# Layer matrices split in SBUF within each K stage, rings of four, local numbers as bytes

## The edit

The matrices of a layer are loaded, unsplit, in that layer's own K stage and split there into tiles that last until the end of the score stage; `w_d` in DRAM is gone. x, skip rows and x turned have rings of four. x and skip rows are loaded by GpSimd's queue, the first two matrices by SyncE's. The local destination numbers are stored as bytes (255 for none, -1 before) and have four buffers in place of two. In the first K stage the key tiles lie in the shared work area.

```diff
+XS = 4
+LOCALS = 4
+NONE = 255
@@ keys
-        x = ph.sb("x", [P, 2, C])
-        skip = None if first else ph.sb("skip", [P, 2, C])
+        x = ph.sb("x", [P, XS, C])
+        skip = None if first else ph.sb("skip", [P, XS, C])
-        xt = ph.sb("xt", [P, 2, 2, KC, P], F32R)
+        xt = ph.sb("xt", [P, XS, 2, KC, P], F32R)
-            matrices = [(l, n, m[l]) for l in range(LAYERS) for n, m in enumerate((k.Wk, k.Wq, k.Wv, k.Ws))]
-            split_at = [w_k, k.wq] + [split[i % 2] for i in range(2, len(matrices))]
+        matrices = (k.Wk, k.Wq, k.Wv, k.Ws)
+        raw = ph.sb("raw", [P, 2, KC, C])
+        split_at = (w_k, k.wq, k.w_v, k.w_skip)
             @block.sync
-                load(0)
-                if not first:
-                    for part in range(2):
-                        sp.dma_start(w_k[part][:]..., k.w_d[layer, 0, part]).then_inc(w_in, 16)
-                load(1)
+                for i in range(2):
+                    sp.dma_start(raw[:, i], matrices[i][layer].rearrange("(c p) n -> p c n", p=P)).then_inc(raw_in[i], 16)
...
             @block.gpsimd
-                        pool.wait_ge(w_lo, i + 1)
-                        for part in range(2):
-                            pool.dma_start(k.w_d[l, which, part], flat_w(split_at[i][part]).bitcast(F32)).then_inc(split_out[i % 2], 16)
...
+                for b in range(BLOCKS):
+                    u = b % XS
+                    if first:
+                        if b >= XS:
+                            pool.wait_ge(turned, b - XS + 1)
+                        pool.dma_start(x[:, u, :], k.x[b * P:(b + 1) * P, :]).then_inc(x_in[u], 16)
+                    else:
+                        if b >= XS:
+                            pool.wait_ge(x_ready, b - XS + 1)
+                        pool.dma_start(skip[:, u, :], k.skip_d[layer - 1][b * P:(b + 1) * P, :]).then_inc(x_in[u], 16)
+                    if b in (XS + 1, XS + 3):
+                        i = 2 + (b - XS) // 2
+                        pool.wait_ge(w_lo, i - 1)
+                        pool.dma_start(raw[:, i % 2], matrices[i][layer].rearrange("(c p) n -> p c n", p=P)).then_inc(raw_in[i], 16)
             @block.scalar
-                    if b >= 2:
-                        act.wait_ge(product, b - 1)
-                        act.wait_ge(xt_stored[u], 16 * (b // 2))
+                    if b >= XS:
+                        act.wait_ge(product, b - XS + 1)
+                        act.wait_ge(xt_stored[b % XS], 16 * (b // XS))
...
+                    if b in (10, 12):
+                        weight_high(b // 2 - 3)
             @block.vector
+                low_part(0)
+                weight_low(0)
...
+                    if b in (11, 13):
+                        weight_low((b - 1) // 2 - 3)
@@ score
-        local = ph.sb("local", [P, 2, PAIR], BF16)
+        local = ph.sb("local", [P, LOCALS, PAIR], U8)
-                        load_local(PAIRS * half + i + 2, i % 2)
+                        load_local(PAIRS * half + i + LOCALS, i)
-                for part in range(2):
-                    sp.dma_start(w_v[part][:]..., k.w_d[layer, 2, part]).then_inc(v_in, 16)
-                for part in range(2):
-                    sp.dma_start(w_skip[part][:]..., k.w_d[layer, 3, part]).then_inc(s_in, 16)
```

More of the change, by code:

```diff
@@ L24 @@
 F32R = mybir.dt.float32r
-BF16 = mybir.dt.bfloat16
+U8 = mybir.dt.uint8
 I32 = mybir.dt.int32
@@ L171, in build_step_tables @@
         key = ph.sb("key", [P, STEP_GROUPS, SE])
-        local16 = ph.sb("local16", [P, STEP_GROUPS, SE], BF16)
+        local8 = ph.sb("local8", [P, STEP_GROUPS, SE], U8)
         key_t = k.key_t[:].rearrange("p (s t) -> p s t", t=TPS)
@@ L198, in _ @@
                     sp.dma_start(k.local_d[g * P * SE:(g + 1) * P * SE].rearrange("(p e) -> p e", p=P),
-                                 local16[:, g, :]).then_inc(local_out, 16)
+                                 local8[:, g, :]).then_inc(local_out, 16)
                 sp.wait_ge(local_out, 16 * STEP_GROUPS)
@@ L285, in _ @@
                 link(v.tensor_tensor(inside[:], inside[:], inside_hi[:], ALU.mult))
-                for out, of in ((local, local), (key, sdst_f)):
-                    link(v.tensor_scalar(out[:], of[:], 1.0, None, ALU.add))
+                for out, of, none in ((local, local, NONE), (key, sdst_f, -1)):
+                    link(v.tensor_scalar(out[:], of[:], float(-none), None, ALU.add))
                     link(v.tensor_tensor(out[:], out[:], inside[:], ALU.mult))
-                    link(v.tensor_scalar(out[:], out[:], -1.0, None, ALU.add))
-                v.tensor_copy(local16[:], local[:]).then_inc(local_known, 1)
+                    link(v.tensor_scalar(out[:], out[:], float(none), None, ALU.add))
+                v.tensor_copy(local8[:], local[:]).then_inc(local_known, 1)
                 dve.wait_ge(turned, 1)
@@ L353, in keys @@
         out_ps = [ph.ps(f"out_ps{i}", [P, C]) for i in range(2)]
-        flat_xt = lambda u, part: xt[:, u, part].rearrange("p c n -> p (c n)")
+        flat_xt = lambda b, part: xt[:, b % XS, part].rearrange("p c n -> p (c n)")
+        matrices = (k.Wk, k.Wq, k.Wv, k.Ws)
+        raw = ph.sb("raw", [P, 2, KC, C])
+        split_at = (w_k, k.wq, k.w_v, k.w_skip)
         if first:
-            matrices = [(l, n, m[l]) for l in range(LAYERS) for n, m in enumerate((k.Wk, k.Wq, k.Wv, k.Ws))]
-            raw = ph.sb("raw", [P, 2, KC, C])
-            split = [[ph.sb(f"split{i}_{part}", [P, KC, C], F32R) for part in ("hi", "lo")] for i in range(2)]
-            split_at = [w_k, k.wq] + [split[i % 2] for i in range(2, len(matrices))]
-            flat_w = lambda t: t[:].rearrange("p c n -> p (c n)")
             key_t = k.key_t[:, 0:TILES].rearrange("p (c g) -> p g c", g=CT)
-            key8_all = ph.sb("key8", [P, SLOTS])
-            key8 = key8_all[:].rearrange("p (g c h) -> p g c h", g=CT, h=HEADS)
-            key_s = ph.sb("key_s", [P, SLOTS])
+            key8_all, key_s = k.work[:, 0:SLOTS], k.work[:, SLOTS:2 * SLOTS]
+            key8 = key8_all.rearrange("p (g c h) -> p g c h", g=CT, h=HEADS)
             fresh = ph.sb("fresh", [P, SLOTS + 1])
@@ L374, in keys @@
             ends_turned, marks, fresh_known, fresh_out = (ph.sem(n) for n in ("ends_turned", "marks", "fresh_known", "fresh_out"))
[L375 to L379, removed]
+        raw_in = [ph.sem(f"raw_in{i}") for i in range(len(matrices))]
+        w_hi, w_lo = ph.sem("w_hi"), ph.sem("w_lo")
         bias_in, rows_in, rows_hi, rows_split, rows_put = (ph.sem(n) for n in ("bias_in", "rows_in", "rows_hi", "rows_split", "rows_put"))
-        x_in = [ph.sem("x_in0"), ph.sem("x_in1")]
+        x_in = [ph.sem(f"x_in{u}") for u in range(XS)]
         x_ready, turned = ph.sem("x_ready"), ph.sem("turned")
         hi_ready, lo_ready, product, out_done = ph.sem("hi_ready"), ph.sem("lo_ready"), ph.sem("product"), ph.sem("out_done")
-        xt_stored = [ph.sem("xt_stored0"), ph.sem("xt_stored1")]
+        xt_stored = [ph.sem(f"xt_stored{u}") for u in range(XS)]
         k_stored = [ph.sem("k_stored0"), ph.sem("k_stored1")]
@@ L391, in _ @@
             def _(sp):
-                def load(b):
-                    u = b % 2
-                    if first:
-                        if b >= 2:
[L397 to L403, removed]
-                load(0)
-                if not first:
-                    for part in range(2):
-                        sp.dma_start(w_k[part][:].rearrange("p c n -> p (c n)").bitcast(F32), k.w_d[layer, 0, part]).then_inc(w_in, 16)
-                load(1)
+                for i in range(2):
+                    sp.dma_start(raw[:, i], matrices[i][layer].rearrange("(c p) n -> p c n", p=P)).then_inc(raw_in[i], 16)
                 sp.dma_start(bias_k[:], k.bk[layer].partition_broadcast(P)).then_inc(bias_in, 16)
@@ L412, in _ @@
                     sp.dma_start(rows_raw[32 * i:32 * i + 1, :], b[layer:layer + 1, :]).then_inc(rows_in, 16)
-                if not first:
-                    for part in range(2):
-                        sp.dma_start(k.wq[part][:].rearrange("p c n -> p (c n)").bitcast(F32), k.w_d[layer, 1, part]).then_inc(w_in, 16)
                 for b in range(BLOCKS):
[L417 to L420, removed]
+                    if b == 3:
                         sp.wait_ge(rows_split, 1)
@@ L425, in _ @@
                     sp.wait_ge(lo_ready, b + 1)
-                    sp.dma_start(k.xt_d[b * P:(b + 1) * P, :], xt[:, u].rearrange("p a c n -> p (a c n)").bitcast(F32)
-                                 ).then_inc(xt_stored[u], 16)
+                    sp.dma_start(k.xt_d[b * P:(b + 1) * P, :], xt[:, b % XS].rearrange("p a c n -> p (a c n)").bitcast(F32)
+                                 ).then_inc(xt_stored[b % XS], 16)
                     sp.wait_ge(out_done, b + 1)
-                    sp.dma_start(k.k_d[b * P:(b + 1) * P, :], k_out[:, u, :]).then_inc(k_stored[u], 16)
```

(103 more changed lines are left out.)

13 lines of the change are left out of this document (2 added, 11 removed).

## The program it belongs to

```python
for l in range(2):
    q = (x @ Wq[l] + bq[l]).reshape(N, H, D)      # k, v alike
    a = (q[dst] * k[src]).sum(-1) * scale
    e = jnp.exp(a - segment_max(a, dst)[dst])
    alpha = e / (segment_sum(e, dst)[dst] + 1e-16)
    agg = segment_sum(alpha[:, :, None] * v[src], dst).reshape(N, C)
    x = agg + (x @ Ws[l] + bs[l]) + enc
x = layer_norm(x, ln_g, ln_b)
x = jax.nn.relu(x @ W1 + b1) @ W2 + b2 + x
x = layer_norm(x, ln_g, ln_b) + enc               # added to x and normed once more
```

## The kernel as it stood

| what | us |
|---|---|
| median of 3 runs (2428.3 to 2441.78) | 2440.68 |
| the profiled execution, its own time | 2449.82 |
| its span | 2448.0 |
| PE / DVE / POOL / ACT busy | 1932.9 / 1829.9 / 1504.1 / 1457.3 |
| first K stage: first turned block, last K store issued, first instruction of the score stage | 46.1, 178.82, 189.84 |
| second K stage: last store of x turned | 1233.6 |

### One profiled run, no edit

One profiled execution on the slowest core, in us unless ns is written; L12 is line 12 of the kernel. 1 busy time (PEld: TensorE's weight loads), 2 busy tenths in 40 slices (PEclk: granted clock), 3 DMA queues, 4 the chain that ended last, 5 costly groups with the idle time before them and its releaser, 6 DMA issues. The chain is left out here.

```text
span 2448.0 us, 46083 instructions
## 1 busy us (share of the span) xinstructions
PE 1932.9 (79%) x7640; PEld 1435.2 (59%) x7641; DVE 1829.9 (75%) x2565; ACT 1457.3 (60%) x8269; POOL 1504.1 (61%) x1514
## 2 busy tenths in 40 slices
PE   1756899989649888886778989896498888859997
PEld 1544666666438555554556666664386555547876
DVE  5434788878899777775548888789897777777994
ACT  1214787878758666662137888787596666642222
POOL 1006777777567777771057777775677777747653
PEclk8877999999769999998989999997699999989999
DMA  2888889899667777776688889987677777761111
GB/s 82 287 341 307 286 287 295 283 296 293 219 190 210 210 210 211 210 210 212 208 296 294 286 290 290 281 297 222 204 211 210 210 210 210 210 201 64 57 35 50
DMA packets 203069, 549.32 MB, mean 224 GB/s; under 512 B 37850, under 2 KB 60762, under 8 KB 199460
## 3 DMA queue, kind: packets, MB, share of 16 engines
q0 software_dynamic: 116736, 390.69, 51.7%
q1 hardware_dynamic: 86180, 157.18, 19.1%
HBM read 475.71 MB, written 71.71 MB: 224 GB/s over the span
## 5 line engine op out<-in xcount | busy, mean ns | idle before, releaser
L699 POOL DMA_INDIRECT all_work<-k_rows,all_work x704 | 670.7, 953 | 251.0 <-issue 190.8
L699 POOL DMA_INDIRECT coll_rows<-v_rows,coll_index x704 | 666.8, 947 | 227.8 <-issue 202.2
L1137 PE MATMUL coll_banks<-coll_ev,coll_hot 128*128 128x260 f32 x2816 | 690.2, 394 | 130.2 <-DVE all_work L1210 110.4
L1001 ACT ACTIVATE all_work<-all_work 128x64 f32<-128x64 f32 x2752 | 662.8, 242 | 203.1 <-DVE all_work L918 179.5
L1137 PEld LDWEIGHTS coll_banks<-coll_ev,coll_hot 128*128 128x128 f32 x2816 | 516.0, 191 | 304.3 <-DVE all_work L1210 229.8
L1273 ACT ACTIVATE coll_ev<-coll_rows,graph_edge 128x64 f32<-128x64 f32 x2112 | 542.5, 335 | 227.5 <-DMA coll_rows<-v_rows,coll_index 227.3
L883 PE MATMUL score_q_ps<-score_q,score_hot 128*128 x1408 | 427.1, 429 | 112.6 <-DVE score_hot L909 82.0
L1001 ACT ACTIVATION_READ_ACCUMULATOR all_work<-all_work (+1 forms) x2752 | 515.2, 187 | 0.0
L918 DVE TENSOR_TENSOR all_work<-score_q_ps,all_work 128x1024 f32<-128x1024 f32 x352 | 429.7, 1221 | 76.4 <-ACT all_work L1001 21.8
L883 PEld LDWEIGHTS score_q_ps<-score_q,score_hot 128*128 128x128 f32 x1408 | 275.3, 203 | 220.1 <-issue 168.8
L1198 DVE TENSOR_TENSOR coll_ev<-coll_rows,coll_banks 128x640 f32<-128x640 f32 x352 | 288.1, 819 | 132.9 <-DMA coll_rows<-v_rows,coll_index 129.6
(11 more groups left out here) (230 smaller groups left out, 2257.2 us busy)
## 6 DMA issues: line engine op xcount, KB each, us to landing
score_local<-local_dst SPq DMA_DIRECT2D x176, 128.0 KB
score_xt<-x_turned SPq DMA_DIRECT2D x42, 512.0 KB, 6.3
x_turned<-keys_xt SPq DMA_DIRECT2D x40, 512.0 KB, 4.9
all_work<-k_rows,all_work POOLq DMA_INDIRECT x704, 5.6
coll_rows<-v_rows,coll_index POOLq DMA_INDIRECT x704, 3.7
k_rows<-keys_k_out SPq DMA_DIRECT2D x40, 256.0 KB, 2.0
score_skip<-in_x SPq DMA_DIRECT2D x40, 256.0 KB, 4.6
v_rows<-score_v_out SPq DMA_DIRECT2D x40, 256.0 KB
```

The source lines that it names most:

```text
L699: nc.gpsimd.indirect_dma_start(rows[:, slot, t, :], None, table, at).then_inc(arrived[slot], 16)
L1001: last = nc.scalar.activation(at, at, ACT.Copy, accum_out=k.edge[:, bass.ds(n * TPS + t, 1), h:h + 1].rearrange("p a b -> p (a b)"))
L1137: last = nc.tensor.matmul(sums[s % SUMS][:, part, :], m, ev[:, s % EVS, t, part * AGG // 2:(part + 1) * AGG // 2], start=t == 0, stop=t == ...
```

## Measured

Faster: a run takes 4.5% less time than it did.

| | before | after |
|---|---|---|
| median, us | 2442.94 (10 runs, 2428.3 to 2454.68) | 2331.02 (10 runs, 2329.83 to 2336.84) |
| ratio, 95% interval | | 0.9547 [0.9525, 0.9568] |
| span of the profiled execution, us | 2448.0 | 2330.8 |
| DMA bytes over the span, MB | 549.32 | 512.55 |

A forecast was written before the change was run, and what follows sets the result against it. It took the first K stage as bound by transfers, the second as held by rings of two, the score stages as paced by GpSimd's gathers: 2441 - 52 - 20 - 20, about 2348 us, range 2305 to 2388.

The forecast's parts named there:

- One term: Both score stages: weight loads gone and local rows halved save 10 us each, 20 us.
- the largest: First K stage: four loads and twelve stores removed, 16.8 MB, and the last store's landing gone, save 52 us.
- First K stage, 52 us forecast: Bound by transfers; 16.8 MB less at 334 GB/s is 50 us, with the last store's landing 52 us.
- Second K stage, 20 us forecast: Held by rings of two; rings of four and loads on their own queue give 87 instead of 111 us, less extra splits.
- Score stages, 20 us forecast: 8 MB of weight loads go, local rows are halved; 10 us saved in each of two stages of some 470 us.
- The cap: Score stages: GpSimd's gathers run almost back to back, so only their 22.0 us of waits on VectorE can be won.
- Collect and the tail: The stages outside the K and score stages: claimed to stay as they were, no saving.
- The way to no gain: K stages: TensorE's clock stays low, each some 117 us and more, gathers pace score stages; about 2430 us; within 1%: 0.04.
- The rival's numbers: K stages at low TensorE clock: 12 x 0.39 + 4 x 0.27 = 5.8 us a block, about 2430 us; within 1%: 0.04.

## Looking back

### Why the prediction was right

The forecast was 2348 us within 2305 to 2388, faster; 2331.02 us were measured. The direction and the stages were right. One term was too small, and the largest came out near its size partly by luck.

The main cause of the outcome is that the split matrices no longer travel through DRAM. In the first K stage 16.8 MB are gone and the stage is 55.9 us shorter; writing as many bytes again in that stage, with all else as in the changed kernel, cost 30.0 us. Of 15.9 us that putting back traffic, rings and queue together did not bring back, 7.8 are, by the two traces, the landing of the last 2 MB of split matrices. In the two score stages the loads of those matrices are worth 15.7 us, by subtraction: so much is missing when only the local rows are put back as they were. That is 53.5 us of 117.2, and still 44.3 when the traffic is priced at the 20.8 us that it cost with rings of two. The rows of local numbers are next: back in two buffers and two bytes they cost 28.1 us. Then come the loads' own queue with 13.5 (5.2 in the first K stage and 8.3 in the second) and the rings of four with 12.5 (4.8 and 7.7), by the order in which they were undone: traffic, rings, queue. 8 us stay without a shown cause.

- First K stage, 52 us forecast, 55.9 measured. The size is right, but in part by luck. The forecast took 16.8 MB at 334 GB/s, 50 us, and 2 us for the last store's landing, and gave rings and queue nothing here. But as many bytes put back cost 30.0 us and not 50: with rings of four the DMA engines reached 364 GB/s at 93% busy, and part of the traffic ran beside the blocks' own work. The rest of the 55.9 us are rings (4.8), the loads' queue (5.2), the end of the stage (7.8) and the 8 us that stay open. The equal rates of the stage before and after, 300 and 299 GB/s, look like an account by bytes alone and are a coincidence. The Trainium skill, DMA: Bandwidth & Descriptors, section "Specifications", gives about 358 GB/s as the limit between HBM and one core, half of a stack's 716. With one core running, the 364 GB/s over 120 us are 2% above it and the 416 from 180 to 185 us of the kernel before 16%, so that figure bound no stage here.
- Second K stage, 20 us forecast, 16.0 measured. The mechanism, rings of four and loads on their own queue, is shown: with both undone the stage takes 117.3 us, and 116.9 before, though four matrices are still split there (2.3 us each on VectorE; the forecast counted two and the first), which before came split from DRAM; that exchange shows no cost. The rate rose only from 211 to 243 GB/s; the forecast took it from 226, the rate of the stage's first half, to 290. With the loads behind the stores in one queue, VectorE waited 18.3 us for skip rows, and 5.4 with the loads on their own. The same page, section "Issuing engines are not separate DMA queues", says that issuing from several engines saves only the time that a sequencer takes to start a transfer. The 8.3 us are no more than the 20 loads take SyncE to issue, at 0.43 us each, so their size does not contradict it; but a load also left, to take one of them, 1.0 us after its buffer was free in place of 0.3, since it stood behind a store and the store's wait, which that sentence leaves out. How the 8.3 us divide between the two was not measured.
- Score stages, 20 us forecast, 43.8 measured. This is the step that failed, by size: "over two stages of some 470 us I take 10 us each". The cap itself was well chosen, GpSimd's waits for VectorE: its gathers, 352 at 1.25 us or 440 us a stage, set the floor, and the stages went from 475 and 473 to 452 and 453 us. But the cap of 22.0 us of waits in 380 us is 27.5 us in 475, and it was cut to 10 without a row that says so. Over both stages these waits fell from 57.7 to 25.9 us. The cap also came from a stretch that leaves out the start of the stage, where 4 MB of matrix loads were under way and three of 40 gathers were missing. Measured: lead of the local rows 21.0 us, their bytes 7.1, and 15.7 left over for the matrix loads.
- Collect and the tail were said to stay: 457.1 and 457.2, 464.6 and 463.8, 271.2 and 270.4 us.
- The way to no gain, TensorE's clock staying low in the K stages, went the other way: in the first one the granted clock rose from 0.78 to 1.00. It was low before while TensorE stood waiting for transfers, 84 of 146 us busy; with the waits gone it is busy 72 of 90 us and keeps 2.4 GHz. In the runs that lengthen that stage the clock is 0.87, 0.83, 0.80 and 0.80, in the order of its length. So the low clock went with the waits and did not hold the stage by itself. In the second K stage it hardly moved, 0.88 and 0.90. The rival's numbers don't add up either: from 144 to 117 us saves 27 in the first K stage, which with nothing else gives 2414 us and not 2430. Its 5.8 us for a block are near what rows at 1.2 GHz give (at granted clock 0.54 matmuls start 0.43 us apart and the four transposes take 0.77, 5.9 us in all), but 0.39 and 0.27 us are durations that also stand in rows at 2.4 GHz, where the matmuls start 0.23 us apart.

### What to carry to other kernels

Find the engine that paces a stage and count its waits over the whole stage, the start included; start from that sum, and take less only with a row that says why. Here 57.7 us of such waits stood against a gain of 43.8, and 20 were forecast. A buffer's lead is measured in what its queue waits for and moves ahead of it: here a small row left behind 768 KB and two semaphores, and four buffers in place of two were worth 21.0 us. Parts of a change to one stage overlap, so what one costs when undone alone is not its share: traffic cost 30.0 us over rings of four and 20.8 over rings of two.

### What the runs showed of the hardware

- 364 GB/s, 93% DMA busy, held over 120 us with loads and stores of 256 KB to 1 MB mixed on three queues, and 416 GB/s over 5 us. With rings of two and the same bytes it was 351 over 125 us, with the block loads moved to SyncE's queue as well 337 over 130, and in the kernel before 300 over 146.
- Halving a broadcast row from two bytes to one per element left the one-hot at 497 ns (499 before) and was worth some 7 us in two stages of some 465 us in which the DMA engines are 85 to 88% busy.
- The granted clock over the first K stage fell as its waits grew: 1.00 for a stage of 90 us, 0.87 for 104, 0.83 for 120, 0.80 for 125 and 130, 0.78 for 146, with the same 346 recorded matmuls and transposes in each.
